# Six graph layers on one core: normalizing, transposing and multiplying the attention results part by part

### What is the reference?

```python
h = relu(layernorm(x)); x = x + L0(h)   # attention, mean over heads, + bias
h = relu(layernorm(x)); x = x + L1(h)   # attention, below
h = relu(layernorm(x)); x = x + L2(h)   # three spline convolutions with batch norm
h = relu(layernorm(x)); x = x + L3(h)   # attention, mean over heads
# L1, and the like in L0 and L3:
denom = segment_sum(e, dst)
msg = segment_sum(e[:, :, None] * v[src], dst)
out = (msg / maximum(denom, 1e-16)[:, :, None]).reshape(N, 32) @ Wo
return h + out
```

### Which lines change?

VectorE no longer waits for all four parts of the gathers. It waits for one part, clamps, inverts and multiplies that part's tiles (4 multiplications a part, 16 a layer in place of 4), and goes on to the next part. TensorE waits, before the transposes of each chunk, for the part in which that chunk lies. `s_fin` is now raised twice, behind the products of chunk 3 (tiles 0 to 15 done) and behind those of the last chunk, and VectorE adds each half to x behind its own count. `PART = (0, 0, 1, 1, 2, 2, 3)` gives each chunk's part and `PARTN = [8, 8, 8, 1]` the tiles of each part; both were there before.

```diff
--- before.py
+++ after.py
@@ -1279,19 +1279,24 @@
 
                 a, pf = ATT[l], PF[l]
                 w = pf + H
+                cm = comb[:, 0:NT * w].rearrange("p (t c) -> p t c", c=w)
+
+                def normalized(i):
+                    t, n = sum(PARTN[:i]), PARTN[i]
+                    dve.wait_ge(s_comb[i], 16 * n * (l + 1))
+                    d = cm[:, t:t + n, pf:w]
+                    c(v.tensor_scalar(d, d, 1e-16, None, ALU.max))
+                    c(v.reciprocal(d, d))
+                    for hh in range(H):
+                        m = pf // H
+                        v.tensor_tensor(cm[:, t:t + n, hh * m:(hh + 1) * m], cm[:, t:t + n, hh * m:(hh + 1) * m],
+                                        cm[:, t:t + n, pf + hh:pf + hh + 1].to_broadcast([P, n, m]), ALU.mult).then_inc(s_norm, 1)
+
                 for i in range(4):
-                    dve.wait_ge(s_comb[i], 16 * PARTN[i] * (l + 1))
-                cm = comb[:, 0:NT * w].rearrange("p (t c) -> p t c", c=w)
-                d = cm[:, :, pf:w]
-                c(v.tensor_scalar(d, d, 1e-16, None, ALU.max))
-                c(v.reciprocal(d, d))
-                for hh in range(H):
-                    m = pf // H
-                    v.tensor_tensor(cm[:, :, hh * m:(hh + 1) * m], cm[:, :, hh * m:(hh + 1) * m],
-                                    cm[:, :, pf + hh:pf + hh + 1].to_broadcast([P, NT, m]), ALU.mult).then_inc(s_norm, 1)
-                dve.wait_ge(s_norm, 4 * (a + 1))
-                dve.wait_ge(s_fin, a + 1)
+                    normalized(i)
+                dve.wait_ge(s_norm, 16 * (a + 1))
                 for i, (t, m) in enumerate(((0, 16), (16, NT - 16))):
+                    dve.wait_ge(s_fin, 2 * a + i + 1)
                     ps = bank[6 + i][:, 0:m * F].rearrange("p (t c) -> p t c", c=F)
                     c(v.tensor_tensor(x[:, t:t + m, :], x[:, t:t + m, :], ps, ALU.add))
                 if l == 0:
@@ -1657,7 +1662,6 @@
                 w = pf + H
                 wt = {0: w0cat, 1: wo, 5: wvocat}[l]
                 cm = comb[:, 0:NT * w].rearrange("p (t c) -> p t c", c=w)
-                pe.wait_ge(s_norm, 4 * (a + 1))
                 pe.wait_ge(s_w, 16 * (NW + 5))
 
                 def products(i):
@@ -1666,14 +1670,16 @@
                     for k in range(m):
                         n = t + k
                         last = mm(bank[6 + n // 16][:, (n % 16) * F:(n % 16 + 1) * F], aT[i % 2][0:pf, k * P:(k + 1) * P], wt[:, :], start=True, stop=True)
-                    return last
+                    if i in (3, NCH - 1):
+                        last.then_inc(s_fin, 1)
                 for i, (t, m) in enumerate(CH):
+                    pe.wait_ge(s_norm, 16 * a + 4 * (PART[i] + 1))
                     for k in range(m):
                         last = tr(bank[4 + i % 2][0:pf, k * P:(k + 1) * P], cm[:, t + k, 0:pf], ident[:, :])
                     last.then_inc(s_aT, 1)
                     if i:
                         products(i - 1)
-                products(NCH - 1).then_inc(s_fin, 1)
+                products(NCH - 1)
 
             def convolution(l):
                 q = CONV[l]
```

### What did one profiled run look like?

How to read it: one execution, slowest core, us unless ns; L and a number is a source line. 1 busy time by engine, 2 the same in 40 slices (tenths; PEclk the granted TensorE clock), 3 DMA queues, 4 the chain that set the end, 5 groups by cost and what they waited for, 6 DMA issues and landing times.

```text
span 7976.5 us, 235225 instructions
## 1 busy us (share of the span) xinstructions
PE 6347.2 (80%) x80590; PEld 5462.1 (68%) x80590; DVE 5976.7 (75%) x21048; ACT 3452.4 (43%) x7642; POOL 5225.1 (66%) x5432
## 2 busy tenths in 40 slices
PE   3666766666776886888868999799998999788886
PEld 2666655656665665555547998699887989577775
DVE  9666665555555997887777888688877888599996
ACT  0222222222222332666644555455554555466664
POOL 1777777777775222777766777577766777477775
PEclk9555555565555886999979999899998999788887
DMA  1100002000001222222211111111111111122221
GB/s 56 62 2 2 2 2 35 16 16 16 16 16 38 49 48 59 39 39 39 39 29 29 29 29 29 24 30 29 29 26 28 29 29 29 38 38 39 39 39 35
DMA packets 492182, 242.78 MB, mean 30 GB/s; under 512 B 267378, under 2 KB 476392, under 8 KB 489255
## 3 DMA queue, kind: packets, MB, share of 16 engines
q1 hardware_dynamic: 318928, 149.99, 8.5%
q0 software_dynamic: 173184, 91.94, 8.0%
HBM read 170.73 MB, written 70.71 MB: 30 GB/s over the span
## 4 chain that ended last, share of the span: by engine, by line
POOL 25%; PE 24%; DVE 22%; issue 21%; DMA 4%; DVEq 2%; ACT 1%; POOLq 0%; SPq 0%; ACTq 0%
PE bank L1714 16%; POOL rows L652 8%; POOL d_sorted L627 8%; POOL d_slots L627 7%; DVE comb L1321 4%; DMA d_sorted<-row_st,pos_st 3%; DVE conv L1138 2%; PE bank L1579 2%; DVE comb L1345 2%; DVE sc_ L1098 2%; PE bank L1692 2%; DVE window L1362 2%; POOL comb L662 2%; PE bank L1704 1%; DVE runmax L1155 1%
## 5 line engine op out<-in xcount | busy, mean ns | idle before, releaser
L652 POOL DMA_INDIRECT rows<-d_tab,idx_st x3321 | 3189.0, 960 | 1338.4 <-issue 928.4
L1943 ACT ACTIVATE conv<-bank 128x512 f32<-128x512 f32 x1476 | 1396.0, 1102 | 731.7 <-PE bank L1692 722.7
L1714 PE MATMUL bank<-comb 128*128 128x160 bf16 x16740 | 1234.2, 234 | 98.7 <-DVE comb L1345 66.8
L1714 PEld LDWEIGHTS bank<-comb 128*128 128x128 bf16 x16740 | 1160.8, 98 | 148.4 <-DVE comb L1345 96.9
L627 POOL DMA_INDIRECT d_sorted<-row_st,pos_st x984 | 943.4, 959 | 322.4 <-issue 288.2
L627 POOL DMA_INDIRECT d_slots<-pay_st,pos_st x784 | 758.4, 967 | 251.4 <-issue 250.8
L1506 PE MATMUL bank<-conv 128*128 128x25 f32 x3536 | 853.9, 368 | 0.0
L1506 PEld LDWEIGHTS bank<-conv 128*128 128x128 f32 x3536 | 816.5, 301 | 0.0
L1321 DVE TENSOR_SCALAR comb<-comb,colid 128x384 bf16<-128x384 f16 x1860 | 506.3, 335 | 375.6 <-PE bank L1714 369.2
L1692 PE MATMUL bank<-fill,conv 32*128 32x64 f32 x23616 | 743.1, 273 | 0.0
L1613 PE MATMUL bank<-comb,conv 128*128 128x320 bf16 x3720 | 599.4, 326 | 159.6 <-ACT conv L1860 158.1
(11 more groups left out here) (332 smaller groups left out, 12752.8 us busy)
## 6 DMA issues: line engine op xcount, KB each, us to landing
rows<-d_tab,idx_st POOLq DMA_INDIRECT x3321
comb<-d_lo SPq DMA_DIRECT2D x372, 96.0 KB
d_sorted<-comb SPq DMA_DIRECT2D x16, 1107.0 KB
rows<-d_sorted SPq DMA_DIRECT2D x123, 144.0 KB, 2.2
d_blk<-conv SPq DMA_DIRECT2D x246, 66.0 KB
comb<-d_lo_a SPq DMA_DIRECT2D x248, 64.0 KB
d_sorted<-row_st,pos_st POOLq DMA_INDIRECT x984, 2.1
d_slots<-pay_st,pos_st POOLq DMA_INDIRECT x784, 2.1
```

The costliest lines, as they stand in the source:

```text
L652: pool.indirect_dma_start(out=rows[b][:, r * f:(r + 1) * f], out_offset=None, in_=D[f"tab{l}"], in_offset=bass.IndirectOffsetOnAxis(ap=idx ...
L1714: last = mm(spread_x[:, j, :, :], oh[:, k, j * P:(j + 1) * P], xparts[:, part, :, :].rearrange("p (a k) f -> p k a f", k=LO)[:, k, :, :], ...
L1943: last = cp(view[:, i, :, :, :], bank[4 + i][:, :].rearrange("p (j b k) -> p j b k", j=R, k=16), ACT.Copy)
```

### What were the times without the change?

| What | Value |
|---|---|
| median of 3 runs | 7974.75 us (7973.12 to 7974.83) |
| profiled execution | 7978.21 us |
| its span | 7976.5 us |
| TensorE busy (matmul) | 6347.2 us, 80% |
| VectorE busy | 5976.7 us, 75% |
| GpSimd busy | 5225.1 us, 66% |
| ScalarE busy | 3452.4 us, 43% |
| mean granted TensorE clock | 0.791 of full |

### What happened to the run time?

About level: a run takes 0.43% less time than it did.

The changed kernel takes 7936.26 us (median of 5 runs, 7934.53 to 7941.35), the kernel before 7973.12 us in the same comparison: ratio 0.9957, 95% interval 0.9945 to 0.9968, so 25 to 44 us less. 31 runs of the kernel before, beside all experiments, lie between 7965.92 and 7981.3 us with a median of 7972.07.

A forecast was written before the change was run, and what follows sets the result against it. Each attention layer's end was taken as a pure sequence of last gather, division, TensorE and addition. Savings of 13, 9 and 11.7 us sum to about 34, less 1 to 2, giving 7942 us, with 7930 to 7955 for 8 in 10.

The forecast's parts named there:

- What bounds the stage: Attention layer ends: pure sequence of last gather, division of 25 tiles, TensorE's seven chunks, addition; each microsecond cut leaves the total.
- The last layer, about 13 us: Layer 5's end: 16 tiles through while gathers run, TensorE done at 7956.5; saves 12.7 plus 0.7 for the addition.
- The first layer, 9 us: Layer 0's end: TensorE starts behind the first division at 3114.4, not 3122.8; 8.4 us go, with the addition 9.
- The second layer, 11.7 us: Layer 1's end: preparation until 4166.1, TensorE starts at 4167.3, not 4178.3; 11 us, with the addition 11.7.
- A deduction of 1 to 2 us for more instructions and for VectorE meeting GpSimd: Taken off the 34 us sum: more, smaller instructions and VectorE meeting GpSimd's gathers cost 1 to 2 us.
- The other side: Stages behind: TensorE's broken-up work lowers its granted clock; 0.7% loss costs over 45 us, about 7985 us; slower 0.02.

### Why was the prediction right?

The main cause of the gain is that VectorE and TensorE take up the first of the 25 node tiles without waiting for GpSimd's last gather and for the division of all tiles. TensorE's first transpose stood 7.9, 4.9 and 7.4 us behind the issue of the last gather in the three attention layers (layers 0, 1 and 5), and stands 0.6, 6.0 and 16.6 us ahead of it now. Only in the last layer are the first 16 tiles, but for one product, through before the last gather is issued. From the issue of the last gather to the last addition, the three attention layers took 24.9, 23.8 and 24.5 us before and take 15.7, 12.2 and 11.3 now: 34.0 us less, out of a measured 36.9 (interval 25 to 44). With the parts kept, but VectorE held until every gather had landed, the kernel took 7964.65 us, only 7.4 less than before (interval 0 to 15).

**What bounds the stage: right.** It was read as a plain sequence of landing, division, TensorE and addition, with the next layer norm waiting for the sum. Every variant moved the time by what it cut from that sequence in the trace, within its interval. With the parts kept but all gathers awaited first, the cut was 8.4 us and the time fell by 7.4. With TensorE held for all divisions it was 10.5 and 8.7, with the change in layer 5 alone 12.8 and 13.9, and with the change in layers 0 and 1 alone 20.7 and 16.0.

**The last layer, about 13 us: right, 13.2.** The forecast was that TensorE resumes 3.3 us behind the issue of the last gather with 9 tiles and a product of four tiles left, and ends 10.6 us behind it. It resumes at 3.35 us (7918.80 less 7915.45) and ends at 10.7 (7926.16).

**The first layer, 9 us: right, 9.2.** VectorE's preparation for the coming layers runs while the gathers land, so the first part is not taken up when it lands but when that work ends; TensorE started 2.1 us behind it (3117.19, preparation until 3115.10) and then ran 15.7 us almost without a gap. There the end is set by when TensorE can start, not by the last gather.

**The second layer, 11.7 us: right, 11.6.** The same, with preparation until 4157.14 and TensorE from 4158.56.

**A deduction of 1 to 2 us for more instructions and for VectorE meeting GpSimd: too large, about 0.3 us.** A layer of 128-wide rows now costs VectorE 6.7 us of division (three parts of 1.96 us and one of 0.85) in place of 4.7, but behind the last gather of layer 5 only the third part's 1.96 us count, and those were in the sum already. The gathers issued beside a division's multiplications in layer 5 took 1.05 and 1.07 us in place of 0.94. The Trainium skill, "SBUF — State Buffer", section "Who interferes with whom", says that a VectorE instruction with two inputs in SBUF contends with a GpSimd instruction that reads SBUF; this trace agrees. Such delays lie ahead of the last gather and so outside the 34.0 us. From the issue of the first gather to the last addition the ends took 56.1, 65.6 and 54.5 us before and 47.0, 54.0 and 41.5 after, 33.7 us less. Of the 6 us by which 7936 lies below the predicted 7942, 1.6 are in the baseline (7973.12 us, where the forecast started from 7974.75) and 1.2 in this deduction. The other 3.2, by which the medians' 36.9 us exceed the traces' 33.7, are within the spread of runs, 15 us over 31 runs of the kernel before.

**The other side, TensorE at a lower granted clock in the stages behind: did not happen.** The windows run from the last addition of one attention layer to the last gather of the next (columns: us, busy us and instructions of PE, PEld, DVE, ACT and POOL, granted clock, DMA share, GB/s). Before, behind layers 0 and 1:

```profile
3139.93:4173.46 1033.53, 798.38 (x5148) 528.53 (x5148) 813.51 (x2909) 602.81 (x1486) 753.51 (x763) 0.88 0.23 41
4197.23:7945.93 3748.70, 3379.83 (x59941) 3028.33 (x59941) 3077.80 (x7604) 2093.47 (x3402) 2565.28 (x2683) 0.92 0.19 32
```

After:

```profile
3133.53:4164.52 1030.99, 806.54 (x5175) 533.96 (x5175) 815.73 (x2921) 605.76 (x1489) 753.03 (x763) 0.88 0.24 42
4176.68:7915.45 3738.77, 3347.22 (x59981) 2986.67 (x59981) 3078.90 (x7616) 2095.69 (x3406) 2566.51 (x2682) 0.94 0.19 32
```

The clock behind the changed stages is 0.88 and 0.94, where it was 0.88 and 0.92. The 10 us by which the second stretch is shorter are not shown to be a gain of the change: with it in layers 0 and 1 alone the stretch was 3751.0 us, with neither of them changed 3736.0, both at a clock of 0.94. The forecast's price for this side was also high: 0.7% of TensorE's 6347.2 busy us is 44 us, not over 45, and it is lost in full only if TensorE is what the program waits for throughout, while TensorE makes up 24% of the chain of waits of the kernel before.

Over the end of layer 5 itself, which nothing follows, the granted clock is 0.50 in both kernels, which is the 1.2 GHz level, with TensorE idle ahead of it in both. The windows are 50 us of before and 40 us of after. Before:

```profile
7920.00:7970.00 50.00, 15.77 (x75) 15.40 (x75) 5.42 (x8) 3.86 (x7) 20.47 (x22) 0.50 0.14 31
```

After:

```profile
7890.00:7930.00 40.00, 16.16 (x75) 15.56 (x75) 8.79 (x27) 3.86 (x7) 20.04 (x21) 0.50 0.20 42
```

TensorE's work costs nearly the same at both, 15.8 and 16.2 us; it was moved, not made faster.

### What carries over to other kernels?

Where a stage waits for a long row of gathers, look at when each lands and not at when the last does: all work that needs only the early ones can leave the path, but only if every engine of the chain takes it in parts. With VectorE alone in parts the kernel took 7963.35 us, with both in parts 7936.26. The price of the stage behind its last gathers is then the last large part's division plus the tiles left over, or, where the dividing engine has other work ahead in its program, the moment at which it is free. For a gain of tens of microseconds in a kernel of 8 ms, measure the changed stretches in the trace between fixed events, and start early enough to see delays of the gathers too: a single pair of profiles differed by 43.7 us where 34.0 belonged to the change.

### What did the runs show of the hardware that was not expected?

In layer 1 one gather's issue on GpSimd took 4.69 us, five times the 0.94 of an undisturbed one, while a long VectorE multiplication with two inputs in SBUF ran. Timeline of the changed kernel, GpSimd and then the multiplication:

```profile
4151.69 1.27 POOL L662 DMA_INDIRECT comb<-d_blk,last_i  x1 [0.30 <-issue]
4153.27 4.69 POOL L662 DMA_INDIRECT comb<-d_blk,last_i  x1 [0.30 <-issue]
4158.26 0.96 POOL L662 DMA_INDIRECT comb<-d_blk,last_i  x1 [0.30 <-issue]
...
4152.88 4.26 DVE L945 TENSOR_TENSOR work<-work,conv 128x3936 f32<-128x3936 f32 x1
```

The multiplication ran from 4152.88 to 4157.14, and the gather ended 0.8 us behind it, which is nearly an undisturbed gather's 0.94 us. The kernel before shows the same pair, 4.26 us from 4161.84 and 4.69 us from 4162.23, and so do all four variants (4.68 or 4.69 us). "SBUF — State Buffer" of the Trainium skill, section "SBUF: two separate sides", says that the pair of ports shared by the two engines is an exclusive lock held for the whole instruction, also for a VectorE operation with two SBUF inputs against a GpSimd one that reads SBUF. These traces agree, as far as one overlap in each kernel can show it; no run here varied the multiplication's length or the order of the two.
